# Reading a group's tile and place numbers ten at a time, in an edge pass of a graph network

## The diff under test

Before, every tile number (SP) and every place number (TensorE, ScalarE) is loaded by itself, with a bounds check at run time. After, SP loads the ten tile numbers of a group at once; TensorE loads the ten place numbers from pair 1 of this group to pair 0 of the next at once, after the first features of a group; ScalarE does the same for the pairs from 2 on; none has a bounds check. SP also stores the five sums of a group in two transfers (three and two) where there were five, and loads the node rows with one transfer in place of two. The counts that others wait for follow from that.

```diff
-    def tile_of(self, sp, u, i, p):
-        col = self.column(u, i, p)
-        col = slice(col, col + 1) if isinstance(u, int) else ds(col, 1)
-        return sp.value_load(self.k["slots"][0:1, 0, col], min_val=0, max_val=T - 1)
+    def columns(self, u):
+        return slice(u * G, (u + 1) * G) if isinstance(u, int) else ds(u * G, G)
+    def tiles_of(self, u):
+        return self.nc.values_load_multi_w_load_instructions(
+            self.k["slots"][0:1, 0, self.columns(u)], engines=(mybir.EngineType.SP,), min_val=0, max_val=T - 1,
+            skip_runtime_bounds_check_because="slot_rows counts at most T begins, less one, and not below 0")[1]
 
     def rows_of_nodes(self, sp, u, par):
-        for i in range(2):
-            lo = self.column(u, i, 0)
-            rows = self.tables["local"][lo:lo + PAIRS] if isinstance(u, int) else self.tables["local"][ds(lo, PAIRS)]
-            sp.dma_start(self.drow[i * WIN:(i + 1) * WIN, par], rows[None].to_broadcast([WIN, PAIRS, P])
-                         ).then_inc(self.s_dr[par], 16)
+        rows = self.tables["local"][self.columns(u)].rearrange("(i q) e -> i (q e)", i=2)
+        sp.dma_start(self.drow[:, par].rearrange("p q e -> p (q e)"),
+                     rows[:, None].to_broadcast([2, WIN, PAIRS * P])).then_inc(self.s_dr[par], 16)
 
-    def features(self, sp, u, par, p):
+    def features(self, sp, par, p, tiles):
         for i in range(2):
-            t = self.tile_of(sp, u, i, p)
+            t = tiles[self.column(0, i, p)]
...
-        def window_of(eng, u, i, p):
-            col = column(u, i, p)
-            col = slice(col, col + 1) if isinstance(u, int) else ds(col, 1)
-            return eng.value_load(k["slots"][0:1, 1, col], min_val=0, max_val=NW - 1)
+        def places_from(engine, u, first, n):
+            lo = u * G + first
+            col = slice(lo, lo + n) if isinstance(u, int) else ds(lo, n)
+            return nc.values_load_multi_w_load_instructions(
+                k["slots"][0:1, 1, col], engines=(engine,), min_val=0, max_val=NW - 1,
+                skip_runtime_bounds_check_because="a slot less its tile is at least 0 and below NW by slot_rows")[1]
...
-            def store(u, par, p):
-                sp.wait_ge(s_res, u * PAIRS + (p + 1))
-                lo = u * (G * WIN) + 2 * p * WIN
-                rows = tables["part"][lo:lo + P] if isinstance(u, int) else tables["part"][ds(lo, P)]
-                sp.dma_start(rows, res[:, par, p]).then_inc(s_st[par], 16)
+            def store(u, par, p0, p1):
+                sp.wait_ge(s_res, u * PAIRS + p1)
+                lo, n = u * (G * WIN) + p0 * P, (p1 - p0) * P
+                rows = tables["part"][lo:lo + n] if isinstance(u, int) else tables["part"][ds(lo, n)]
+                sp.dma_start(rows.rearrange("(p q) r -> q p r", q=P), res[:, par, p0:p1]).then_inc(s_st[par], 16)
...
                 if has_c and not early(u, 2):
-                    for p in range(PAIRS - 2, PAIRS):
-                        store(u - 2, par, p)
+                    store(u - 2, par, PAIRS - 2, PAIRS)
                 if has_c:
-                    for p in range(PAIRS - 2):
-                        store(u - 1, 1 - par, p)
+                    store(u - 1, 1 - par, 0, PAIRS - 2)
...
             def load_next(u, par):
                 loads.index(sp, u + 1, 1 - par)
                 loads.rows_of_nodes(sp, u + 1, 1 - par)
+                tiles = loads.tiles_of(u + 1)
                 for p in range(PAIRS):
-                    loads.features(sp, u + 1, 1 - par, p)
+                    loads.features(sp, 1 - par, p, tiles)
...
-            def queries(u, par, p):
+            def queries(u, par, p, window):
                 pair = u * PAIRS + p
-                window = window_of(te, u, 0, p)
...
+                    if has_a and p == 0:
+                        places = places_from(mybir.EngineType.PE, u, 1, PAIRS - 1 if is_last(u) else G)
                     if has_a and p + 1 < PAIRS:
-                        queries(u, par, p + 1)
+                        queries(u, par, p + 1, places[p])
+                    elif has_a and not is_last(u):
+                        turn_logits(u, par)
+                        queries(u + 1, 1 - par, 0, places[G - 1])
                     elif has_a:
                         turn_logits(u, par)
-                        if not is_last(u):
-                            queries(u + 1, 1 - par, 0)
...
-            def odd_queries(u, p):
+            def odd_queries(u, p, window):
                 pair = u * PAIRS + p
-                window = window_of(act, u, 1, p)
...
             def stage(u, par, half2, has_a, has_c):
                 if isinstance(u, int) and u == 0:
+                    first = places_from(mybir.EngineType.Activation, 0, PAIRS, 2)
                     for p in range(2):
-                        odd_queries(0, p)
+                        odd_queries(0, p, first[p])
+                if has_a:
+                    places = places_from(mybir.EngineType.Activation, u, PAIRS + 2, PAIRS - 2 if is_last(u) else G)
                 for p in range(PAIRS):
                     if has_a:
-                        odd_ahead(u, p)
+                        odd_ahead(u, p, places)
```

More of the change, by code:

```diff
@@ L174, in column, with index @@
         return u * G + i * PAIRS + p
-    def tile_of(self, sp, u, i, p):
-        col = self.column(u, i, p)
-        col = slice(col, col + 1) if isinstance(u, int) else ds(col, 1)
-        return sp.value_load(self.k["slots"][0:1, 0, col], min_val=0, max_val=T - 1)
-    def rows_of_nodes(self, sp, u, par):
-        for i in range(2):
-            lo = self.column(u, i, 0)
-            rows = self.tables["local"][lo:lo + PAIRS] if isinstance(u, int) else self.tables["local"][ds(lo, PAIRS)]
-            sp.dma_start(self.drow[i * WIN:(i + 1) * WIN, par], rows[None].to_broadcast([WIN, PAIRS, P])
-                         ).then_inc(self.s_dr[par], 16)
-    def index(self, sp, u, par):
-        col = slice(u * G, (u + 1) * G) if isinstance(u, int) else ds(u * G, G)
-        sp.dma_start(self.si[:, par], self.k["src_col"][:, col]).then_inc(self.s_index[par], 16)
-    def features(self, sp, u, par, p):
-        for i in range(2):
-            t = self.tile_of(sp, u, i, p)
+    def columns(self, u):
[4 more added lines that the diff above has]
+            skip_runtime_bounds_check_because="slot_rows counts at most T begins, less one, and not below 0")[1]
+    def rows_of_nodes(self, sp, u, par):
+        rows = self.tables["local"][self.columns(u)].rearrange("(i q) e -> i (q e)", i=2)
+        sp.dma_start(self.drow[:, par].rearrange("p q e -> p (q e)"),
+                     rows[:, None].to_broadcast([2, WIN, PAIRS * P])).then_inc(self.s_dr[par], 16)
+    def index(self, sp, u, par):
+        sp.dma_start(self.si[:, par], self.k["src_col"][:, self.columns(u)]).then_inc(self.s_index[par], 16)
+    def features(self, sp, par, p, tiles):
+        for i in range(2):
+            t = tiles[self.column(0, i, p)]
             sp.dma_start(self.ft[:, par, i, p],
@@ L202, in first_group @@
             self.rows_of_nodes(sp, 0, 0)
-        self.features(sp, 0, 0, p)
+            self.first_tiles = self.tiles_of(0)
+        self.features(sp, 0, p, self.first_tiles)
 def setup_and_first(nc, a, tables, k, loads):
@@ L830, in load_next @@
                 loads.rows_of_nodes(sp, u + 1, 1 - par)
+                tiles = loads.tiles_of(u + 1)
                 for p in range(PAIRS):
-                    loads.features(sp, u + 1, 1 - par, p)
+                    loads.features(sp, 1 - par, p, tiles)
             stages(sp, stage)
-            for p in range(PAIRS - 2, PAIRS):
-                store(HALVES - 1, 1, p)
+            store(HALVES - 1, 1, PAIRS - 2, PAIRS)
             for i in range(2):
-                sp.wait_ge(s_st[i], 16 * PAIRS * (HALVES // 2))
+                sp.wait_ge(s_st[i], 16 * 2 * (HALVES // 2))
         @block.gpsimd
@@ L920, in stage @@
                         features(0, 0, 0, p)
-                    queries(0, 0, 0)
+                    queries(0, 0, 0, places_from(mybir.EngineType.PE, 0, 0, 1)[0])
                 if has_c:
@@ L958, in evacuate @@
                 if p == 0 and not early(u, 2):
-                    act.wait_ge(s_st[par], half2 * (16 * PAIRS))
+                    act.wait_ge(s_st[par], half2 * (16 * 2))
                 nc.scalar.copy(res[:, par, p], ps_s[:, pair_slot(par, p), 0:ROW]).then_inc(s_res, 1)
-            def odd_queries(u, p):
+            def odd_queries(u, p, window):
                 pair = u * PAIRS + p
-                window = window_of(act, u, 1, p)
                 if not isinstance(u, int) or pair >= PAIRS:
@@ L969, in odd_queries, with odd_ahead @@
                                ).then_inc(s_odd, 1)
-            def odd_ahead(u, p):
+            def odd_ahead(u, p, places):
                 if p + 2 < PAIRS:
-                    odd_queries(u, p + 2)
```

(12 more changed lines are left out.)

## The computation

```
def _tconv(x, src, dst, edge_attr, Wq, bq, Wk, bk, Wv, bv, We, Ws, bs):
    q = (x @ Wq + bq).reshape(n, H, C)            # n = 3125, H = 4, C = 64
    k = (x @ Wk + bk).reshape(n, H, C)
    v = (x @ Wv + bv).reshape(n, H, C)
    e = (edge_attr @ We).reshape(-1, H, C)        # 50000 x 194 @ 194 x 256
    kj = k[src] + e
    vj = v[src] + e
    logits = einsum('ehc,ehc->eh', q[dst], kj) / sqrt(C)
    m = segment_max(logits, dst)
    ex = exp(logits - m[dst])
    a = ex / (segment_sum(ex, dst)[dst] + 1e-16)
    return segment_sum(vj * a[:, :, None], dst).reshape(n, H * C) + x @ Ws + bs

h = relu(_tconv(layernorm(x), ...))               # layer 1
x = x + _tconv(h, ...)                            # layer 2
x = x + ffn(layernorm(x))                         # top 2 of 8 experts
```

## The kernel as it stood

| what | before |
|---|---|
| median of 3 runs | 2367.5 us (2364.96 to 2373.12) |
| the profiled execution's own time | 2366.24 us |
| its span in the profile | 2364.4 us |
| TensorE (PE) matmuls busy | 1964.9 us (83%) |
| VectorE (DVE) busy | 1675.8 us (71%) |
| ScalarE (ACT) busy | 1363.9 us (58%) |
| GpSimd (POOL) busy | 1224.0 us (52%) |
| bytes moved, mean rate | 480.98 MB, 203 GB/s |

### One profiled run, no edit

How to read it: one execution, slowest core, us unless ns; L and a number is a source line. 1 busy time by engine, 2 the same in 40 slices (tenths; PEclk the granted TensorE clock), 3 DMA queues, 4 the chain that set the end, 5 groups by cost and what they waited for, 6 DMA issues and landing times. The chain is left out here.

```text
span 2364.4 us, 52767 instructions
## 1 busy us (share of the span) xinstructions
PE 1964.9 (83%) x9157; PEld 1202.6 (51%) x9158; DVE 1675.8 (71%) x2842; ACT 1363.9 (58%) x4886; POOL 1224.0 (52%) x1259
## 2 busy tenths in 40 slices
PE   6889999999999995688999999999999501499994
PEld 2355555555555553234555555555555301466663
DVE  7678888888888884686888888888888446622221
ACT  2238887787878784123788888887878401021110
POOL 4256565565656560444565655665655063055553
PEclk9999999999999995899999999999999555599998
DMA  5678888888888883467888888888888476133333
GB/s 169 174 213 255 253 255 247 253 253 251 253 251 249 251 255 114 126 198 211 241 252 256 253 255 251 256 252 252 251 249 257 141 209 188 39 55 53 55 55 85
DMA packets 346600, 480.98 MB, mean 203 GB/s; under 512 B 65992, under 2 KB 279697, under 8 KB 346484
## 3 DMA queue, kind: packets, MB, share of 16 engines
q0 software_dynamic: 87648, 238.07, 37.8%
q1 hardware_dynamic: 258900, 242.35, 32.7%
HBM read 402.70 MB, written 97.79 MB: 212 GB/s over the span
## 5 line engine op out<-in xcount | busy, mean ns | idle before, releaser
L852 POOL DMA_INDIRECT e_work<-kv_table,e_si x880 | 900.7, 1023 | 618.1 <-PE e_ps_s L899 409.3
L871 PE MATMUL e_ps_e<-e_we,e_ft 112*128 112x256 f32 x3520 | 885.7, 395 | 24.8 <-PEq L492 10.6
L950 ACT ACTIVATE e_work<-e_work 128x64 f32<-128x64 f32 x3520 | 888.4, 335 | 11.5
L871 PEld LDWEIGHTS e_ps_e<-e_we,e_ft 112*128 112x128 f32 x3520 | 638.8, 191 | 241.7 <-issue 156.4
L1007 DVE TENSOR_TENSOR e_work<-e_work,e_ps_e 128x1024 f32<-128x1024 f32 x440 | 535.2, 1216 | 28.3 <-DMA e_work<-kv_table,e_si 27.0
L1018 DVE TENSOR_TENSOR e_prod<-e_work,e_ps_q 128x512 f32<-128x512 f32 x440 | 301.6, 685 | 160.6 <-issue 119.3
L884 PE MATMUL e_ps_q<-q,e_hotT 64*128 x880 | 306.0, 428 | 67.8 <-issue 66.5
L899 PE MATMUL e_ps_s<-e_work,e_seg 128*64 128x264 f32 x1760 | 298.7, 418 | 12.2 <-issue 12.2
L887 PE MATMUL e_ps_q<-e_q_odd,e_hotT 64*128 64x256 f32 x880 | 306.4, 428 | 0.0
L1025 DVE TENSOR_REDUCE e_lg<-e_prod 128x8 f32<-128x512 f32 x440 | 300.0, 682 | 3.0
L968 ACT COPY e_q_odd<-q 64x256 f32 x440 | 176.8, 402 | 212.9 <-issue 184.4
(11 more groups left out here) (260 smaller groups left out, 1678.1 us busy)
## 6 DMA issues: line engine op xcount, KB each, us to landing
e_ft<-in_ft SPq DMA_DIRECT2D x880, 112.0 KB
partials<-e_res SPq DMA_DIRECT2D x440, 132.0 KB
e_drow<-local_dst SPq DMA_DIRECT2D x176, 80.0 KB
e_work<-kv_table,e_si POOLq DMA_INDIRECT x880
kv_table<-first_outs SPq DMA_DIRECT2D x25, 256.0 KB
skip<-skip_table SPq DMA_DIRECT2D x2, 3200.0 KB, 14.6
kv_table<-middle_outs SPq DMA_DIRECT2D x25, 256.0 KB
w<-in_w1x SPq DMA_DIRECT2D x8, 512.0 KB
```

Of the source, the lines that this page charges most:

```text
L852: nc.gpsimd.indirect_dma_start(work[:, par, i, p, KAT:SLOT], None, tables["kv"], bass.IndirectOffsetOnAxis(si[:, par, g:g + 1], 0), bounds ...
L871: mm = nc.tensor.matmul(ps_e[:, pair_slot(par, p), i], ft[:, par, i, p, c], we[:, c], start=(c == 0), stop=(c == 1))
L950: mul = nc.scalar.activation(row[:, h * HW:h * HW + C], row[:, VAT + h * C:VAT + (h + 1) * C], ACT.Copy, scale=row[:, h * HW + C:(h + 1) * ...
```

## A guess before measuring

TensorE was taken to set the pace in the edge stages, its matmuls filling 378.6 of 400 us. Saving 0.5 of 0.81 us a group, 88 x 0.51 = 45 us, gave likeliest 2322 us, range 2280 to 2360.

## Measured

Slower: a run takes 4.5% more time than it did.

| what | after |
|---|---|
| median of 4 runs | 2473.2 us (2471.28 to 2478.3) |
| before, in the same comparison, median of 4 | 2366.5 us |
| ratio after to before | 1.0449, interval 1.0423 to 1.0475 |
| span of the profiled execution | 2470.1 us |
| PE / DVE / ACT / POOL busy | 1986.8 / 1658.5 / 1373.9 / 1225.5 us |

The account below looks back on a forecast made before the run.

Parts of the forecast that it names:

- the merged stores move the same bytes: Store transfers on SP: merging leaves the bytes unchanged, and features are already there in time, so no gain.
- SP's side: Queue that issues transfers: gets through its group some 5 us sooner, which pays nothing.
- the sum: TensorE's wait ahead of a group's first queries: 88 groups x 0.51 = 45 us saved, at most 88 x 0.81 = 71.
- strongest way to the other side: VectorE waits for delayed gathers, 0.7 us a group beyond the gain, ending near 2385 us; slower by over 0.3%: 0.06.
- shorter burst of features: Feature transfers issued in a shorter burst, on transfer engines already 85% busy, delay the gathers until VectorE waits.
- The step that carried the gain: TensorE, first queries of a group: taking the checked load from behind the turn removes 0.5 of 0.81 us.
- hidden behind eight feature matmuls: TensorE: next group's first place number is read with nine others much earlier, behind eight feature matmuls.
- the turn of the logits: TensorE waits for the last logits, then loads the place number; 0.81 us wait before first queries, 23 times, 18.7 us.
- a checked load at 0.5 us: Estimated from SP's queue: feature transfers with a load 1.09 us each, transfers without one 0.58 us each.
- ScalarE's loads hardly matter: ScalarE loses up to 51.0 us of unnamed idle per 400 us but, with 323 busy, follows TensorE.

## Afterwards

### Why the prediction was wrong

The prediction was 2322 us, 45 us faster; the kernel became 107 us slower, 2473.2 us against 2366.5.

**The main cause: the merged transfer of node rows runs, by the packet counts, on 2 of the 16 transfer engines; it makes about two thirds of the loss.** Before, each of two transfers filled 64 partitions, with 64 rows outermost on both sides; the merged one has a source of two blocks, each repeated for 64 partitions. With this one edit alone the kernel took 2439.6 us against 2368.5, 71 us more, and with the whole change but this edit 2405.6 against 2473.2, 68 us less. With two transfers kept, but each with two blocks outermost, it took 2474.7 us. The small packets, of which each engine is taken to write one at the end of its share, show the engines: merging these transfers alone took 2640 of them off the execution, 88 x 16 for the transfers saved and 88 x 14 for those that are left, so each of these ends on 2 engines where it was 16. The packet records of the rows themselves agree. From 300 to 700 us, the most of a group's 128 packets that were under way at once were 8 to 14 before, and 3 or 4 with this edit alone; from the first start to the last end the 128 took 2.5 us before and 5.1 us with it (medians over the groups).

That two engines go with two blocks outermost, and not with one transfer in place of two, the run with two such transfers shows: its packets of 4 bytes fell from 48145 to 45681, by 176 x 14.

Why that costs so much can be estimated. A group's node rows are 128 packets of 1280 B, with a median of 55 ns in the packet records. On 16 engines that is 8 each, 0.44 us; on two it is 64 each, 3.5 us, so these two have 3.1 us more to do in each group. Before, a group took 17.1 us (400 us for 23.4 groups) with the engines 85% busy, so each had some 2.6 us left. As an estimate, the two engines are overfull by half a microsecond a group, 44 us in all; measured alone were 71. It is a rough one, as packet records overlap on an engine (up to 23 at once on the 16 before). Every transfer that an index list drives, the gathers among them, has 16 of the 4-byte packets (18192 for 1137 such transfers before), so by the same count a gather ends on all 16 engines and would have to wait for these two. The waits fit that: VectorE's wait for gathered rows rose from 27.0 to 127.7 us by this edit alone. The mean busy share from 300 to 700 us, 85% before and with the whole change, hides it, since it is a mean over 16.

The waits do not add up to the time, though. With this edit alone VectorE's wait for the node rows themselves fell from 29.0 to 1.4 us, so part of the 100.7 us has only moved from one wait to the other. And the wait for gathers by itself is no proof of slow transfers: with the ten place numbers on TensorE alone, where no transfer is changed, it rose to 52.3 us. There the gathers also waited longer for TensorE's sums to free their buffers, 487.8 us in all against 409.3 before.

**The step that failed first: "the merged stores move the same bytes", so SP's side was left out of the sum.** The prediction put SP's side at nothing and did not speak of the node rows at all; merged, they cost 71 us. It judged transfers by bytes and number and not by how a transfer is spread. It also named the right engine waiting in its strongest way to the other side, VectorE for the gathers, at 2385 us, but gave a shorter burst of features as the reason. That burst is at most a smaller part: with SP's ten-number load alone, which shortens the burst to 5.03 us in one group, the kernel took 2410.0 us against 2369.3, with 84.3 us of waits for gathers. With all that SP does after the change (ten numbers at once, two stores, one node-row transfer) and the other engines as before, the kernel took 2510.8 us, and spreading the features there from 5 us to some 6 to 10 brought it only down to 2504.7.

**The step that carried the gain failed too: the ten place numbers are not hidden behind eight feature matmuls.** That the checked load stood behind the turn of the logits was right: with the ten place numbers on TensorE alone the first queries of one group waited 0.17 us, where one group had 0.59 before and the average was 0.81. But the load of ten then held up the second queries of that group by 1.13 us, behind features of 1.99 us. Over 400 us the waits ahead of queries that no other engine ended went from 18.7 to 26.3 us, and the kernel took 2396.9 us against 2368.5. So the wait was moved and made larger. The sum priced a checked load at 0.5 us and took a load of ten as hidden, without a price.

What the price is, ScalarE shows: with the whole change its idle ahead of the first copy of a group became one piece of 2.4 us (52.4 us in 22 pieces), where the checked loads had left 0.53 us of idle each (51.0 us in 96 pieces). In idle time ten at once cost about as much as five by themselves with their checks (5 x 0.53 = 2.65 us). The load itself took 2182 ns for ten on ScalarE and 2407 on TensorE, 0.22 and 0.24 us for each number, where a single one had taken 281 and 307 ns before (medians). And of the ten that ScalarE and TensorE each load, five are for the other engine's slots.

**Right was that ScalarE's loads hardly matter.** The ten place numbers on ScalarE alone cost 6 us (2374.5 against 2368.5), and with its single loads put back in the whole change the kernel still took 2472.1 us.

What stays open: 37 us are left of the loss without the merged node rows. The ten place numbers on TensorE (28 us alone) and the ten tile numbers on SP (41 alone) are more than enough for it and must overlap; how they share it was not measured. Whether the tile numbers cost by the shorter burst, or by SP's silence while it loads ten numbers (2.8 us ahead of the features in one group; the load itself took 1.33 to 2.74 us), is open too. The merged stores by themselves were not tried; with them, and without the merged node rows, no more is left than the other parts explain. But all of SP's edits together lost 142 us, 30 more than the node rows (71) and the tile numbers (41) by themselves; how the merged stores and TensorE's clock share these is not shown.

### What to carry to other kernels

When transfers are merged, look at the outermost dimension and not only at the bytes: here a source of two blocks put 160 KB a group on two engines, by the packet counts, and cost 71 us where fifteen parts in a hundred of the engines' time seemed free. The count of packets under 512 B on the profile page, compared before and after, told the spread here without any further run. And a load of many numbers at once has a price for each number, 0.22 us on ScalarE and 0.24 on TensorE here; taken out of one wait it needs a place that hides all of it, and only the numbers that the engine uses.

### What the runs showed of the hardware that was not expected

A stall of TensorE was followed by a lower clock and by longer matmuls. In the kernel with SP's edits alone (ten tile numbers at once, two stores, one node-row transfer), TensorE stood idle 1.95 us ahead of one group's first queries, and then the granted clock fell from 1.00 to 0.50 for some 3.4 us. Windows of that kernel (stretch, length, busy time and records of PE, PEld, DVE, ACT, POOL, granted clock, busy share of the transfer engines, GB/s):

```profile
496.00:498.00 2.00, 0.06 (x2) 0.01 (x1) 1.56 (x3) 1.32 (x6) 1.01 (x1) 1.00 0.89 267
498.00:500.00 2.00, 2.00 (x10) 0.99 (x11) 0.90 (x3) 0.38 (x1) 0.00 (x0) 0.74 0.88 181
500.00:502.00 2.00, 2.00 (x6) 1.55 (x6) 1.86 (x3) 1.11 (x4) 1.32 (x2) 0.50 0.54 123
502.00:504.00 2.00, 2.00 (x12) 1.01 (x10) 0.27 (x1) 1.58 (x7) 0.70 (x1) 0.91 1.09 324
```

```profile
499.69 3.31 PE L879 MATMUL e_ps_e<-e_we,e_ft 112*128 112x256 f32 x8
...
504.15 1.99 PE L879 MATMUL e_ps_e<-e_we,e_ft 112*128 112x256 f32 x8
```

The eight feature matmuls took 3.31 us there and 1.99 in the next pair. Over the execution the feature matmuls of that kernel were busy 933.7 us, against 885.7 before and 884.4 with the whole change, whose clock stayed at 1.00 from 300 to 700 us where this one had 0.96. So the matmuls of this one line took 49 us more than with the whole change, and the kernel took 38 us more (2510.8 against 2473.2). That the clock makes all of the 38 is not shown, since TensorE's waits differ too. Why the stalls of the whole change, about one microsecond each in two places, left the clock alone while one of two microseconds did not is not shown by these runs.
